# A one-core forward pass of four experts with a bidirectional LSTM: the decoder's last products and router shares reordered, and two chunks of the LSTM's output split earlier

**Profiler page.** The page is one execution under the profiler, slowest core; times in us unless marked ns, Lnnn a source line. Parts: engine busy times, 40 slices in busy tenths (PEclk is TensorE's granted clock), DMA queues, the critical chain, the costliest instruction groups (busy, mean ns, idle before and its releaser), DMA issues.

```text
span 3183.0 us, 61200 instructions
## 1 busy us (share of the span) xinstructions
PE 3008.8 (95%) x23299; PEld 1814.7 (57%) x23299; DVE 1760.6 (55%) x2837; ACT 1434.0 (45%) x2756; POOL 646.4 (20%) x1073
## 2 busy tenths in 40 slices
PE   9898999999998999999998999999999899999996
PEld 3357833334986853333896863333697783333496
DVE  3647844444556954444455964444366784444455
ACT  2647732223557742222557752222356672222354
POOL 0004521112003521111101541111100451111100
PEclk9789999999999999999999999999999999999998
DMA  4000110000000020000000020000000010000000
GB/s 149 1 1 2 61 44 0 0 0 0 1 1 2 3 104 0 0 0 0 1 1 1 3 105 0 0 0 0 1 1 1 2 62 25 0 0 0 0 1 21
DMA packets 7683, 47.23 MB, mean 15 GB/s; under 512 B 1216, under 2 KB 2888, under 8 KB 5832
## 3 DMA queue, kind: packets, MB, share of 16 engines
q1 hardware_dynamic: 7496, 44.60, 3.6%
HBM read 42.99 MB, written 1.61 MB: 14 GB/s over the span
## 4 chain that ended last, share of the span: by engine, by line
PE 79%; DVE 12%; ACT 5%; issue 4%; POOL 0%; DVEq 0%; ACTq 0%; POOLq 0%
PE ps L431 78%; DVE memory L1156 3%; DVE memory L1167 2%; DVE memory L1158 2%; PE ps L738 1%; DVE lstm_sb L1133 1%; ACT memory L1518 1%; ACT memory L1528 1%; DVE memory L382 1%; DVE vbd L382 0%; DVE memory L1149 0%; DVE memory L1169 0%; ACT L1309 0%; DVE memory L906 0%; ACT mixed L1506 0%
## 5 line engine op out<-in xcount | busy, mean ns | idle before, releaser
L431 PE MATMUL ps<-lstm_sb,hidden 128*64 128x512 f32 x6272 | 1379.3, 592 | 6.7 <-POOL hidden L1714 6.7
L431 PEld LDWEIGHTS ps<-lstm_sb,hidden 128*64 128x64 f32 x6272 | 443.3, 137 | 792.9 <-issue 682.5
L1565 ACT ACTIVATE hidden<-ps 128x512 f32<-128x512 f32 x196 | 117.0, 597 | 723.3 <-PE ps L431 715.1
L1708 POOL COPY memory<-hidden 128x128 f32 (+1 forms) x196 | 80.6, 411 | 1198.5 <-DVE hidden L1215 1198.5
L1202 DVE TENSOR_TENSOR cell<-cell,hidden 128x256 f32<-128x256 f32 x196 | 83.4, 425 | 325.6 <-ACT hidden L1565 325.6
L1692 POOL TENSOR_TENSOR memory<-memory 128x784 f32<-128x784 f32 x128 | 195.1, 1524 | 260.4 <-DVE memory L1169 260.4
L1189 DVE COPY ps<-bias 128x1024 f32<-128x1024 f32 x200 | 243.3, 1218 | 0.4
L431 PE MATMUL ps<-lstm_sb_rounded,hidden_rounded 128*128 128x392 f32 x768 | 228.5, 345 | 2.2 <-ACT memory L1309 2.2
L1204 DVE TENSOR_TENSOR hidden<-hidden 128x256 f32<-128x256 f32 x196 | 83.4, 425 | 210.5 <-ACT hidden L1567 210.5
L431 PE MATMUL ps<-mixed_rounded,hidden_rounded 128*128 128x392 f32 x576 | 176.0, 371 | 19.6 <-DVE memory_rounded L1242 17.9
L431 PE MATMUL ps<-lstm_sb_rounded,dec_sb_rounded 128*128 128x392 f32 x544 | 185.7, 341 | 0.0
(11 more groups left out here) (295 smaller groups left out, 5199.6 us busy)
## 6 DMA issues: line engine op xcount, KB each, us to landing
lstm_sb<-in_lstmw SPq DMA_DIRECT2D x4, 4096.0 KB, 13.6
dec_sb<-in_decw SPq DMA_DIRECT2D x4, 1926.5 KB, 7.0
enc_sb<-in_encw SPq DMA_DIRECT2D x4, 1416.0 KB, 10.9
memory<-in_patches SPq DMA_DIRECT2D x3, 1568.0 KB, 14.7
mixed<-in_patches SPq DMA_DIRECT2D x3, 784.0 KB, 16.2
bias<-in_lstmb SPq DMA_DIRECT2D x4, 512.0 KB, 14.3
memory<-in_patches SPq DMA_DIRECT2D x2, 784.0 KB, 7.6
out<-acc SPq DMA_DIRECT2D x1, 1568.0 KB, 5.1
```

Source lines behind the costliest of these rows:

```text
L431: return pe.matmul(o, l, r, start=start, stop=stop, **kw)
L1565: A(gate[:, 0:2 * DF], ps[:, 2 * par, :], ACT.Sigmoid).then_inc(gates, 1)
```

**Old kernel.**

| what | value |
|---|---|
| median of 3 runs | 3188.45 us (3181.71 to 3188.83) |
| the profiled execution: own time / span | 3184.82 us / 3183.0 us |
| mean granted TensorE clock | 0.965 of full |
| PE busy | 3008.8 us (95%) |
| DVE busy | 1760.6 us (55%) |
| ACT busy | 1434.0 us (45%) |
| PE's share of the chain that ended last | 79% |

**Reference program.**

```python
def _expert(x, p):                       # once for each of E = 4 experts
    h = _ln(relu(x @ ew1 + eb1) @ ew2 + eb2, eg, ebeta)
    ...                                  # 16-head attention on 49 tokens an image
    h = o @ aow + aob
    hf = _lstm_dir(h, wif, whf, bf)      # 49 steps forward
    hb = _lstm_dir(h[:, ::-1], wibk, whbk, bbk)[:, ::-1]
    mem = jnp.concatenate([hf, hb], axis=-1)
    gate_s = sigmoid(relu(mem @ sw1 + sb1) @ sw2 + sb2)
    gate_t = tanh(relu(mem @ tw1 + tb1) @ tw2 + tb2)
    g = gate_s * gate_t
    return _ln(relu(g @ dw1 + db1) @ dw2 + db2, dg, dbeta)
w = softmax(x @ router_w + router_b)
out = einsum('ebsd,bse->bsd', outs, w)
```

**Patch.** The router shares get semaphores of their own (`sh`) and no longer stand between `dlo` and `d2`. PE takes narrow products and shares in turn. DVE adds the decoder's bias to a chunk between the rests of the others, and ACT copies shares and squares in turn. The first products of a later half, or of the next expert's encoder, wait for `bias` of the chunk that used their first bank (m = 0) and for `sqrt` only for the second (m = 1). Chunks 0 and 1 of `mem` are rounded and their rests taken without the last time step, around the last LSTM step; the last step's columns follow straight from `hT`. Three groups of products with unused results are put on PE: 9 before the last turn of the LSTM, 2 before the decoder, and 10 before each of the scores of slots 1 and 2. The small products of the encoder's biases move from bank 7 to bank 6.

```diff
-DEC_STEPS = ("mhi mlo s1 srelu shi slo t1 trelu thi tlo s2 sig t2 tanh gate ghi glo d1 drelu dhi dlo route kept "
+DEC_STEPS = ("mhi mlo s1 srelu shi slo t1 trelu thi tlo s2 sig t2 tanh gate ghi glo d1 drelu dhi dlo "
              "d2 bias square var sqrt recip norm weigh add")
+SHARE_STEPS = "route kept"
+LAST_H_WAIT, MEM_WAIT, FIRST_SCORES_WAIT = 9, 2, 10
...
+        def early_parts(c):
+            images = slice(c * BC, (c + 1) * BC)
+            mem = mem4[:, :, chunk(c)].rearrange("p k (b t) -> p k b t", t=T)
+            high = mem_hi[c].rearrange("p (k b t) -> p k b t", k=4, t=T)
+            return [(mem[:, 0:2, :, 0:T - 1], high[:, 0:2, :, 0:T - 1], mem[:, 0:2, :, T - 1], high[:, 0:2, :, T - 1],
+                     hT2[:, :, images]),
+                    (mem[:, 2:4, :, 1:T], high[:, 2:4, :, 1:T], mem[:, 2:4, :, 0], high[:, 2:4, :, 0],
+                     hT2[:, :, 64 + c * BC:64 + (c + 1) * BC])]
...
-                pe.wait_ge(de[7].sem, de[7].after(e, "sqrt", -1))
+                pe.wait_ge(de[7].sem, de[7].after(e, "bias", -1))
...
-                            pe.wait_ge(de[c + STREAMS].sem, de[c + STREAMS].after(e, "sqrt", -1))
-                            if s == 3:
-                                pe.wait_ge(enc_bias, e + 1)
-                        else:
-                            pe.wait_ge(en[c - STREAMS].sem, en[c - STREAMS].after(e, "sqrt"))
-                        product(en, c, enc["w1"], 0, lambda j: xn[:, chunk(c)], 1)
+                        for m in (0, 1):
+                            if i == 0:
+                                pe.wait_ge(de[c + STREAMS].sem, de[c + STREAMS].after(e, ("bias", "sqrt")[m], -1))
+                                if s == 3:
+                                    pe.wait_ge(enc_bias, e + 1)
+                            else:
+                                pe.wait_ge(en[c - STREAMS].sem, en[c - STREAMS].after(e, ("bias", "sqrt")[m]))
+                            last = mm(bank(2 * s + m), enc["w1"][:, m * P:(m + 1) * P], xn[:, chunk(c)])
+                        last.then_inc(en[c].sem, 1)
...
+                    if u in (1, 2):
+                        idle(FIRST_SCORES_WAIT, 5)
...
+                        if last_step:
+                            idle(LAST_H_WAIT, 6)
...
+                        if earlier is not None:
+                            pe.wait_ge(de[earlier].sem, de[earlier].after(e, ("bias", "sqrt")[m]))
...
+                idle(MEM_WAIT, 6)
...
-                            if name == "s1" and i:
-                                pe.wait_ge(de[c - STREAMS].sem, de[c - STREAMS].after(e, "sqrt"))
-                            elif name == "s1" and s == 3:
+                            if name == "s1" and i == 0 and s == 3:
                                 pe.wait_ge(dec_prep, e * DEC_PREP + DEC_PREP)
                             pe.wait_ge(de[c].sem, de[c].after(e, need))
-                            split_product(c, w, DF, lambda j: tile(mem_hi[c], j), lambda j: mem4[:, j, chunk(c)], 4)
+                            split_product(c, w, DF, lambda j: tile(mem_hi[c], j), lambda j: mem4[:, j, chunk(c)], 4,
+                                          earlier=c - STREAMS if name == "s1" and i else None)
...
+                    def share(c):
+                        pe.wait_ge(de[c].sem, de[c].after(e, "drelu"))
                         for g in range(CH // RT):
                             picks, weights = routes(c, g)
-                            last = mm(ps[:, 2 * s + 1, g * RT:(g + 1) * RT], picks, weights)
-                        last.then_inc(de[c].sem, 1)
+                            last = mm(ps[:, 2 * (c % 4) + 1, g * RT:(g + 1) * RT], picks, weights)
+                        last.then_inc(sh[c].sem, 1)
+                    def narrow(c):
+                        pe.wait_ge(de[c].sem, de[c].after(e, "dlo"))
+                        split_product(c, "dw2", P, lambda j: tile(dec_hi[c % 4][1], j),
+                                      lambda j: tile(dec_a[c % 4][1], j), 2, (0,))
+                    first = i * STREAMS
+                    narrow(first)
+                    share(first)
+                    narrow(first + 1)
+                    share(first + 1)
+                    share(first + 2)
+                    narrow(first + 2)
+                    share(first + 3)
+                    narrow(first + 3)
                     for s, c in part:
-                        pe.wait_ge(de[c].sem, de[c].after(e, "kept"))
-                        split_product(c, "dw2", P, lambda j: tile(dec_hi[s][1], j),
-                                      lambda j: tile(dec_a[s][1], j), 2, (0,))
-                    for s, c in part:
+                        pe.wait_ge(sh[c].sem, sh[c].before(e, 1))
                         pe.wait_ge(de[c].sem, de[c].after(e, "square"))
                         mm(bank(2 * s + 1), avg[:, :], tile(dec_a[s][1], 0)).then_inc(de[c].sem, 1)
...
+                def early_rest(c, part):
+                    mem, high, *_ = early_parts(c)[part]
+                    dve.wait_ge(early_hi, e * 4 + 2 * c + (part + 1))
+                    V.tensor_tensor(rounded(mem), mem, rounded(high), ALU.subtract)
+                def last_rest(c):
+                    dve.wait_ge(de[c].sem, de[c].after(e, "mhi"))
+                    for mem, high, last_mem, last_high, h in early_parts(c):
+                        last = V.tensor_tensor(rounded(last_mem), h, rounded(last_high), ALU.subtract)
+                    last.then_inc(de[c].sem, 1)
...
                     V.tensor_tensor(cell[:, :], cell[:, :], gate[:, DF:2 * DF], ALU.mult).then_inc(c_new, 1)
+                    if last:
+                        early_rest(0, 0)
                     dve.wait_ge(gates, k * 3 + 2)
                     V.tensor_tensor(gate[:, 0:DF], gate[:, 0:DF], gate[:, 2 * DF:3 * DF], ALU.mult).then_inc(ig_new, 1)
                     dve.wait_ge(c_new, k * 2 + 1)
                     dve.wait_ge(ig_new, k + 1)
                     V.tensor_tensor(cell[:, :], cell[:, :], gate[:, 0:DF], ALU.add).then_inc(c_new, 1)
+                    if last:
+                        early_rest(0, 1)
...
+                    dve.wait_ge(sh[c].sem, sh[c].before(e, 1))
...
-                rest_mem(0)
+                dve.wait_ge(h_kept, e * (T + 1) + (T + 1))
+                last_rest(0)
+                early_rest(1, 0)
+                early_rest(1, 1)
+                last_rest(1)
                 dve.wait_ge(dec_mean, e + 1)
                 V.tensor_tensor(dec["db2"], dec["db2"], ps[:, 7, 0:1], ALU.subtract).then_inc(dec_prep, 1)
-                for c in (1, 2, 3):
+                for c in (2, 3):
                     rest_mem(c)
                 for i in range(ITERS):
...
-                    for s, c in part:
-                        rest(c, "dhi", dec_a[s][1], dec_hi[s][1])
+                    def add_bias(c):
+                        dve.wait_ge(de[c].sem, de[c].after(e, "d2"))
+                        ts(dec_x[c][0], bank(2 * (c % 4)), dec["db2"], None, ALU.add).then_inc(de[c].sem, 1)
+                    first = i * STREAMS
+                    for s in (0, 1, 2):
+                        rest(first + s, "dhi", dec_a[s][1], dec_hi[s][1])
+                    add_bias(first)
+                    rest(first + 3, "dhi", dec_a[3][1], dec_hi[3][1])
+                    add_bias(first + 1)
                     if i == 0:
                         rest_mem(4)
+                    add_bias(first + 2)
+                    add_bias(first + 3)
+                    if i == 0:
                         rest_mem(5)
-                    for s, c in part:
-                        dve.wait_ge(de[c].sem, de[c].after(e, "d2"))
-                        ts(dec_x[c][0], bank(2 * s), dec["db2"], None, ALU.add).then_inc(de[c].sem, 1)
                     if i == 0:
                         tail(0)
...
+                def early_round(c):
+                    for mem, high, *_ in early_parts(c):
+                        A(rounded(high), mem, ACT.Copy).then_inc(early_hi, 1)
+                def last_round(c):
+                    for mem, high, last_mem, last_high, h in early_parts(c):
+                        last = A(rounded(last_high), h, ACT.Copy)
+                    last.then_inc(de[c].sem, 1)
+                act.wait_ge(x_turned, e * T + T)
+                act.wait_ge(h_saved, e * (2 * T) + (2 * T - 1))
+                early_round(0)
                 lstm_step(T - 1, 0)
+                early_round(1)
+                act.wait_ge(h_kept, e * (T + 1) + (T + 1))
+                last_round(0)
+                last_round(1)
...
-                for c in S4:
+                for c in (2, 3):
...
+                    def keep_share(c):
+                        act.wait_ge(sh[c].sem, sh[c].after(e, "route"))
+                        A(dec_x[c][2], bank(2 * (c % 4) + 1), ACT.Copy).then_inc(sh[c].sem, 1)
+                    def dec_square(c):
```

(80 more changed lines are left out.)

**Outcome.** New time over old: 0.9833, so faster.

| what | before | after |
|---|---|---|
| median of the runs | 3188.45 us | 3131.41 us (3129.82 to 3133.99) |
| ratio of after to before | | 0.9833, 95% interval 0.9818 to 0.9849 |
| profiled execution: own time / span | 3184.82 / 3183.0 us | 3133.99 / 3132.2 us |
| mean granted TensorE clock | 0.965 | 0.983 |
| instructions on PE | 23299 | 23423 |

A forecast was written before the change was run, and what follows sets the result against it. PE was taken to bound the kernel, so only its gaps and clock could give time. Terms of 2.5, 5 and 3 us made 10.5 us an expert, 42 in all, cut to 36: 3152 us, range 3134 to 3170.

The forecast's parts named there:

- From the LSTM to the decoder: Last hidden state's copy to PE's decoder start: 1.2 us in place of 4.2, net about 2.5 us gained an expert.
- The early rests on DVE: Inside the last LSTM step on DVE: two of them can hold up the step's chain by about 1 us.
- The middle of the decoder: Between the decoder's halves: 2 us from a higher clock with spread shares, 3 us from earlier starts, together 5 us.
- The 3 us for the earlier start of the next product: Mid-decoder: biases, squares, variances start earlier; the next product's first bank no longer waits for the square root: 3 us.
- The end of the second half: End of the decoder's second half: same low clock, 0.65, but the encoder still needs ACT and DVE; 3 us gained.
- The deduction: Off the 42 us in all: a tenth or more for low clock that stays and fillers outlasting their wait before the scores.
- The way to the other side: Clock stays low, fillers run at half speed, rests lengthen the last step: about 3200 us; slower overall given 0.03.

**Why the prediction was right in direction and in the places, and where its terms and one reason were off.**

The prediction was 3152 us, between 3134 and 3170; the kernel took 3131.41 us, 2.6 us below the range. 36 us were forecast and 57 us measured (48 to 58 us by the interval).

**The main cause of the outcome.** Of the 57 us, 46.9 us were gained between the last LSTM step and the end of the decoder, over the four experts. PE is freed from waits at three places an expert, and with them goes the lower clock that followed each (0.5 of full). In the share stages (the router shares and narrow products at the end of each decoder half) the low clock had cost more than the waits. Of the 11.0 us that the fourth expert gained, 6.0 us come from the two stages of shares and narrow products (11.7 and 11.5 us before, 8.6 us after), and 4.8 us from the passage from the LSTM to the decoder (3.2 us of gap and 1.5 us of slow products behind it). For the first, the cause is shown by one pair of kernels: both have the orders of before on PE, ACT and DVE with all the rest of the change, and differ only in what PE waits for. With the new waits the kernel took 3129.25 us, with the old ones 3148.86 us, and the eight share stages together 66.4 against 91.8 us. For the second, with the early split of `mem` alone taken back the kernel took 3153.75 us, ratio 0.9894 for 0.9833, about 19 us; with the fillers (products with unused results) alone taken out it took 3147.01 us, of which 8 us are theirs by the stages. These two don't add up: each has in it the slow products that follow when the clock falls in the gap.

**From the LSTM to the decoder, forecast 2.5 us an expert, measured 4.8.** The mechanism was right, and three terms were off, all to the same side. A gap of 1.2 us, in place of 4.2, was expected from the copy of the hidden state to the decoder's first product, and it is 0.8 us. The early rests on DVE were expected to delay the last step by about 1 us; they cost 0.2 us (from the last gate product to DVE's start on the last hidden state 2.1 us, before 1.9 us), since they mostly fit where DVE waited for ACT anyway. And the full clock behind the gap, which the trace puts at 1.5 us, was counted only as something that the fillers may spare in part, some 0.5 us by the sum.

**The middle of the decoder, forecast 5 us, measured 3.3.** It was the right place and the right suspect, the clock of 0.67, but the reason given was not the main one. The step that failed: 2 us were counted for a higher clock because the shares are spread between full products. The share stage gained 3.1 us, and the spread is not what brought them. With all shares in a row, but none of the old waits, the clock stayed full in four of eight stages with PE's order alone put back, and in six of eight with the orders of all three engines put back, and such a stage was even shorter (7.8 us against 8.6); with the old waits as well it fell in all eight. The spread order held the clock in eight of eight, so it is a safeguard. Whether it would hold the clock against the old waits too is open: no run has the two together. The diff had also loosened two waits on PE, the share's from the rest of its chunk to the evacuation of the bank, and the narrow product's from ACT's copy of the share to its own operand, and the prediction didn't count them. The 3 us for the earlier start of the next product were too much: the second half's first product came 1.0 us sooner, and its wide products took 0.8 us longer. With the wait for the square root put back for both banks that product came 1.3 us later and the wide products took 0.9 us less, since they wait there for the rests of `mem`; so the split wait is worth 0.4 us.

**The end of the second half, forecast 3 us, measured 2.9** in the share stage, and some tenths in the passage to the encoder, which differs by more than that from expert to expert.

Together 10.5 us an expert were forecast and 11.0 measured. That the two are so close is partly luck: 2.3 us too little from the LSTM to the decoder and 1.7 us too much in the middle nearly cancel.

**The deduction, 6 us of 42, for low clock that stays and fillers that outlast their wait.** It was not called for. Within the experts low clock remained only around the start of the next encoder. The fillers before the scores didn't outlast their wait: each group of ten took 2.33 us, and PE still waited 0.3 to 0.7 us behind it. The time there changed by nothing that can be told from scatter. Without the deduction the sum would have been 3146 us. Most of what is still missing to 3131 us lies outside the three places: 2.4 us in the start of the program, and 6.2 us in that the medians are further apart than the profiled executions.

**The way to the other side**, fillers at half speed and a longer last step, didn't occur: the nine fillers took 2.12 us at full clock inside a wait that had been 2.4 us.

**What to carry to other kernels.**

On an engine that is busy 95% of the time, look for the waits that it does not need: here two semaphore waits of 0.6 us and at most 1.0 us in a share stage, each for something that the waiting product doesn't read, cost 6.4 us an expert with the slow products behind them. When a diff both reorders and changes what is waited for, price the waits first, and test the two apart; here the old order was as fast as the new once the waits were gone, provided that all three engines had it: with PE's order alone put back the kernel took 3143.4 us, mostly because PE then waited for ACT's squares (4.2 against 2.3 us an expert). Products with unused results paid here where nine of them stood in a wait of 2.6 us just ahead of dense work. They did not pay at the first scores, where they kept the clock full as well but DVE sets the pace, nor could they bridge the gap of 4 us that came back with the late split.

**What was not expected of the hardware.**

- A row of small products was followed by a full clock in some stages and by a low one in others, with no wait among the products in either. 32 products of 32 rows by 98 columns, followed by dense ones, kept the upper level of the clock in ten of sixteen stages and lost it in six. With 0.57 us idle before the last eight, and in the first halves 0.9 to 1.05 us idle behind them, it was lost in eight of eight, and so it was in the kernel before, where PE idled 0.6 to 1.6 us in such a stage. What decides between the ten and the six is left open. In one kernel all four first halves kept it and all four second halves lost it; in the other it was lost in both halves of the third expert and nowhere else.
- Small products are cheap next to each other and dear next to others: at full clock 32 shares in a row took 3.44 us, and the stage 7.8 us; taken in turn with the narrow products it took 8.6 us at the same full clock. A share started 0.27 us after a narrow product, and 0.1 us after another share; six turns between the two kinds in place of one cost 0.8 us.
- The start of the program, unchanged in all kernels, took from 194.4 to 201.5 us, with low-clock stretches at other places from one execution to the next. That scatter of 7 us is larger than the effect of the narrowest experiment (about 5 us, both banks waiting for the square root).
